# Expert slots loaded in five transfers per batch, two PSUM banks per product, scatters moved into the chains' order

### What is the reference?

```python
scores = jax.nn.softmax(xf @ gate_w.T, axis=-1)          # xf: 2048 x 128, E = 8
expert_weights, expert_indices = jax.lax.top_k(scores, K) # K = 2
expert_weights = expert_weights / jnp.sum(expert_weights, axis=-1, keepdims=True)
...
for e in range(E):                                        # w1, w3: 8 x 352 x 128
    m = (flat_idx == e)[:, None]
    xe = jnp.where(m, x_rep, 0.0)
    h = jax.nn.silu(xe @ w1[e].T) * (xe @ w3[e].T)
    out = h @ w2[e].T
    y = y + jnp.where(m, out, 0.0)
y = jnp.sum(y.reshape(T, K, -1) * expert_weights[..., None], axis=1)
...
return x + y                                              # residual, in the caller
```

### What does the change do?

- A batch's 23 tiles are loaded into SBUF by five transfers (3, 5, 5, 5, 5 tiles), each batch into its own buffer, laid over buffers of the chains. Batch 1's transfers are issued after tile 13 of batch 0 has been stored.
- The two up products and the turned hidden rows have two PSUM banks each instead of one. PE turns tile n + 2 (was n + 1), and does so after the hidden rows' turn. ACT copies the turned x two tiles ahead, after the hidden rows' copy. The ring of result tiles has 4 members instead of 3.
- Batch 0's scatter stands on POOL in the chains' slot list, behind chunk 3's last rstd; batch 1's behind the list.
- START of the chunks is (0, 4, 10, 14), was (0, 6, 12, 18).
- The zeroes for the slots are written in turn 14 of the attention, not at the start of the tail.
- The attention's turns 1 to 13 are written out instead of looped.
- The combine waits for each token tile's two gathers alone, and the output leaves in eight transfers instead of four.

```diff
@@ steady (all engines of the attention)
         do_pair(Pair(0, 0), first=True)
-        with eng.Fori(0, 4) as i:
-            for r in range(1, 4):
-                do_pair(Pair(i, r))
-        do_pair(Pair(0, 13))
+        for n in range(1, 14):
+            do_pair(Pair(0, n))
         do_pair(Pair(0, 14), left=1)
         do_pair(Pair(0, 15), left=0)
@@ attention, sync
+                if p.n == 14:
+                    sp.wait_ge(zero_ready, 1)
+                    for h in range(2):
+                        sp.dma_start(XSD[h].rearrange("(n p) d -> p n d", p=128),
+                                     ZERO[:].rearrange("p (o d) -> p o d", o=1).to_broadcast([128, SLOT_TILES, D])
+                                     ).then_inc(zeroed, 16)
@@
-START = (0, 6, 12, 18)
+START = (0, 4, 10, 14)
+X_GROUPS = ((0, 3), (3, 8), (8, 13), (13, 18), (18, 23))
+RING_Y = 4
@@ tail, buffers
-    U_PS, V_PS, X_PS, H_PS, Y_PS = BANK[0:5]
+    U_PS, V_PS, H_PS, X_PS, Y_PS = BANK[0:2], BANK[2:4], BANK[4:6], BANK[6], BANK[7]
-    COMBINE = 14
+    COMBINE, SECOND_IN = 14, 13
@@ tail, sync
-        def tile_in(h, k):
-            if k == 0:
-                sp.wait_ge(slots_out[h], 16 * 2 * HALF)
-            n = h * SLOT_TILES + k
-            if n >= 3:
-                sp.wait_ge(s["xt_psum"], n - 2)
-            sp.dma_start(XS[:, n % 3, :], XSD[h][128 * k:128 * k + 128, :]).then_inc(x_in[n % 3], 16)
+        def tiles_in(h):
+            sp.wait_ge(slots_out[h], 16 * 2 * HALF)
+            for n, (k0, k1) in enumerate(X_GROUPS):
+                sp.dma_start(XS[h][:, k0:k1, :], XSD[h][128 * k0:128 * k1, :].rearrange("(k p) d -> p k d", p=128)
+                             ).then_inc(x_in[n], 16)
...
-        for h in range(2):
-            for k in range(3):
-                tile_in(h, k)
-            for k in range(SLOT_TILES):
-                if k + 3 < SLOT_TILES:
-                    tile_in(h, k + 3)
-                tile_out(h, k)
+        tiles_in(0)
+        for n in range(2 * SLOT_TILES):
+            tile_out(n)
+            if n == SECOND_IN:
+                tiles_in(1)
+            if n == SLOT_TILES + COMBINE + 2:
+                half_out(0)
@@ tail, gpsimd
                 if k == AT["rstd5"]:
                     rstd(c, 3)
+                    if c == CH - 1:
+                        scatter(0)
...
-        for h in range(2):
-            scatter(h)
+        scatter(1)
@@ tail, tensor
             turned(first)
+            turned(first + 1)
             for k in range(SLOT_TILES + 2):
...
                     up(n, experts[k])
-                if k + 1 < SLOT_TILES:
-                    turned(n + 1)
                 if 1 <= k <= SLOT_TILES:
                     hidden_turned(n - 1)
+                if k + 2 < SLOT_TILES:
+                    turned(n + 2)
                 if k >= 2:
                     down(n - 2, experts[k - 2])
@@ tail, vector
         def combine(h):
-            dve.wait_ge(y_in[h], 16 * 2 * HALF)
...
+            for n in range(HALF):
+                i = HALF * h + n
+                dve.wait_ge(y_in[n], 32 * h + 32)
+                own.mark(V.scalar_tensor_tensor(X[:, i, :], YG[:, n, 0, :], RW[:, i:i + 1], X[:, i, :], ALU.mult, ALU.add))
+                own.settle()
+                ins = V.scalar_tensor_tensor(X[:, i, :], YG[:, n, 1, :], EW[:, i:i + 1], X[:, i, :], ALU.mult, ALU.add)
```

More of the change, by code:

```diff
@@ L133, in context_in, with attention_block @@
                  bass.AP(CD.tensor, at + DH * S, [[VW * S, H], [1, S]])).then_inc(ctx_in, 16)
-def attention_block(nc, ctx, io, X, XT, XN, CT, CD, ID, later_loads, loaded, bv_added, ctx_out, ctx_in):
+def attention_block(nc, ctx, io, X, XT, XN, CT, CD, ZERO, XSD, ID, later_loads, loaded, bv_added, zeroed,
+                    ctx_out, ctx_in):
     (x, Wq, bq, Wk, bk, Wv, bv, rel, ident_d, flip_d, sel_d, rows_d) = io
@@ L195, in attention_block @@
     ops_in = [sem(f"ops_in{n}") for n in range(3)]
+    zero_ready = sem("zero_ready")
     LOADS = 2 * (3 + 4 + 1) + 4
@@ L344, in do_pair @@
             else:
-                if p.r == 13:
+                if p.n == 13:
                     for n in range(3):
@@ L357, in _ @@
         pool.memset(MHALF[:], -0.5).then_inc(s["half_ready"], 1)
+        pool.memset(ZERO[:], 0.0).then_inc(zero_ready, 1)
         pool.memset(STEPS[:, 3:5, :], 0.0).then_inc(s["steps_ready"], 1)
@@ L768, in tail_weights, with tail_block @@
     return t, loads
-def tail_block(nc, ctx, t, n_loads, loaded, ident, X, XT, XN_ALL, CT, CD, bv_added, ctx_out, ctx_in, out):
+def tail_block(nc, ctx, t, n_loads, loaded, ident, X, XT, XN_ALL, CT, CD, XSD, zeroed, bv_added, ctx_out, ctx_in, out):
     def sb(name, shape, dt=F32):
@@ L780, in tail_block @@
              "xn4 t4 h2t up_hid hid l2_psum xm t5 xmt logits gap gap_tanh weights mix_w l1_w b1_psum "
-             "b1_sum ones zeros zeroed gamma angle cosine e12 ranks te "
+             "b1_sum ones gamma angle cosine e12 ranks te "
              "xt_psum xst u_psum v_up silu hm hm_t hmt y_psum ys own_a").split()
@@ L788, in tail_block @@
     slots_out, pos_ready = (sems(n, 2) for n in ("slots_out", "pos_ready"))
-    x_in, y_out = (sems(n, 3) for n in ("x_in", "y_out"))
-    y_in, stored = sems("y_in", 2), sems("stored", 2)
+    x_in, y_out = sems("x_in", len(X_GROUPS)), sems("y_out", RING_Y)
+    y_in, stored = sems("y_in", HALF), sems("stored", 2)
     ve_ready, rstd_ready, nb_ready = (sems(n, CH) for n in ("ve", "rstd", "nb"))
-    XSD = [nc.dram_tensor(f"slots_x{h}", (SLOT_TILES * 128, D), F32, kind="Internal").ap() for h in range(2)]
     YD = [nc.dram_tensor(f"slots_y{h}", (SLOT_TILES * 128, D), F32, kind="Internal").ap() for h in range(2)]
@@ L796, in per_chunk @@
         return [sb(f"{name}{c}", shape) for c in range(CH)]
-    X1, X2, XN, KR, KA, TH, U, A, HH, Y = (per_chunk(n, [128, 4, D]) for n in
-                                           ("x1", "x2", "xn", "kr", "ka", "th", "u", "a", "hh", "y"))
+    FIRST = per_chunk("chunk", [128, 6, 4, D])
+    X1, X2, XN, KR, KA, TH = ([FIRST[c][:, n] for c in range(CH)] for n in range(6))
+    U, A, HH, Y = (per_chunk(n, [128, 4, D]) for n in ("u", "a", "hh", "y"))
+    XS = [FIRST[2 * h][:].rearrange("p a g d -> p (a g) d") for h in range(2)]
     XNT = per_chunk("xnt", [128, 513])
@@ L807, in tail_block @@
                                                              ("rstd", [128, 2, 4]), ("nb", [128, 2, 4])))
-    MHALF, ZERO = sb("mhalf", [128, 8]), sb("zero", [128, D])
+    MHALF = sb("mhalf", [128, 8])
     R1W, R2W, K1W, K2W, L1W = t["r"], sb("r_prev", [D, D]), t["k"], sb("k_prev", [D, D]), t["l1"]
@@ L823, in tail_block @@
     TE = [sb(f"te{h}", [128, SLOT_TILES], U32) for h in range(2)]
-    XS, XST = sb("xs", [128, 3, 128]), sb("xst", [128, 2, 128])
-    SU, HM, HMT, YS = sb("su", [128, 2, HID]), sb("hm", [128, 2, 384]), sb("hmt", [128, 2, 384]), sb("ys", [128, 3, D])
+    XST, YS = sb("xst", [128, 2, 128]), sb("ys", [128, RING_Y, D])
+    SU, HM, HMT = sb("su", [128, 2, HID]), sb("hm", [128, 2, 384]), sb("hmt", [128, 2, 384])
     YG = XT[:].rearrange("p (i n d) -> p i n d", n=2, d=D)
@@ L832, in tail_block @@
     GROUPS = range(4)
-    LAST_TILE = SLOT_TILES - 1
-    COMBINE = 14
+    COMBINE, SECOND_IN = 14, 13
     def wide(row):
@@ L858, in _ @@
         context_in(sp, 1, XT, XN_ALL, CD, ctx_in)
-        sp.wait_ge(s["zeros"], 1)
-        for h in range(2):
-            sp.dma_start(XSD[h].rearrange("(n p) d -> p n d", p=128),
-                         ZERO[:].rearrange("p (o d) -> p o d", o=1).to_broadcast([128, SLOT_TILES, D])
-                         ).then_inc(s["zeroed"], 16)
-        def tile_in(h, k):
-            if k == 0:
-                sp.wait_ge(slots_out[h], 16 * 2 * HALF)
-            n = h * SLOT_TILES + k
-            if n >= 3:
-                sp.wait_ge(s["xt_psum"], n - 2)
-            sp.dma_start(XS[:, n % 3, :], XSD[h][128 * k:128 * k + 128, :]).then_inc(x_in[n % 3], 16)
@@ L873, in tile_out @@
-        def tile_out(h, k):
-            n = h * SLOT_TILES + k
+        def tiles_in(h):
[3 more added lines that the diff above has]
+                             ).then_inc(x_in[n], 16)
+        def tile_out(n):
+            h, k = divmod(n, SLOT_TILES)
             sp.wait_ge(s["ys"], n + 1)
-            sp.dma_start(YD[h][128 * k:128 * k + 128, :], YS[:, n % 3, :]).then_inc(y_out[n % 3], 16)
+            sp.dma_start(YD[h][128 * k:128 * k + 128, :], YS[:, n % RING_Y, :]).then_inc(y_out[n % RING_Y], 16)
@@ L878, in half_out @@
         def half_out(h):
-            for c in (2 * h, 2 * h + 1):
-                sp.wait_ge(s["weights"], CH + c + 1)
-                sp.dma_start(out_v[:, 4 * c:4 * c + 4, :], X[:, 4 * c:4 * c + 4, :]).then_inc(stored[h], 16)
-        for h in range(2):
-            for k in range(3):
-                tile_in(h, k)
-            for k in range(SLOT_TILES):
-                if k + 3 < SLOT_TILES:
-                    tile_in(h, k + 3)
-                tile_out(h, k)
```

(88 more changed lines are left out.)

### What did one profiled run look like?

How to read it: one execution, slowest core, us unless ns; L and a number is a source line. 1 busy time by engine, 2 the same in 40 slices (tenths; PEclk the granted TensorE clock), 3 DMA queues, 4 the chain that set the end, 5 groups by cost and what they waited for, 6 DMA issues and landing times. The chain is left out here.

```text
span 874.0 us, 14411 instructions
## 1 busy us (share of the span) xinstructions
PE 640.5 (73%) x4084; PEld 284.0 (32%) x4084; DVE 494.1 (57%) x1601; ACT 431.7 (49%) x812; POOL 133.6 (15%) x171
## 2 busy tenths in 40 slices
PE   5387499989998998999999575684347667367640
PEld 2132123323222232333222353454134445245430
DVE  7569388988888987988950578434101211023212
ACT  4133377777776776777777357542013222123210
POOL 3058000000000000000000133214720003300024
PEclk9576799999999999999999698896569998699985
DMA  5505822211122222012300500000211111111112
GB/s 116 138 13 174 200 52 53 48 38 31 47 48 49 51 51 52 28 41 44 71 5 4 168 1 1 0 1 21 67 33 34 34 31 48 46 34 30 49 38 59
DMA packets 74653, 44.78 MB, mean 51 GB/s; under 512 B 37040, under 2 KB 66848, under 8 KB 74302
## 3 DMA queue, kind: packets, MB, share of 16 engines
q1 hardware_dynamic: 70704, 33.85, 15.7%
q0 software_dynamic: 3472, 9.73, 4.0%
q10 hardware_dynamic: 418, 0.54, 0.3%
HBM read 29.86 MB, written 14.11 MB: 50 GB/s over the span
## 5 line engine op out<-in xcount | busy, mean ns | idle before, releaser
L464 ACT ACTIVATE sb_probs<-psB 128x128 f32<-128x128 f32 (+7 forms) x256 | 165.9, 654 | 113.3 <-PE psB L559 112.0
L689 DVE TENSOR_REDUCE sb_max_parts<-psA 128x1 f32<-128x512 f32 x256 | 176.4, 689 | 72.1 <-PE psA L537 69.9
L537 PE MATMUL psA<-sb_k_operand,sb_q_operand 53*128 53x512 bf16 x512 | 175.2, 405 | 40.2 <-DMA sb_bias_table_parts<-bias_parts 25.5
L548 PE MATMUL psB<-sb_q_operand,sb_k_operand 53*128 53x512 bf16 x512 | 158.7, 391 | 14.8 <-ACT sb_probs L466 14.3
L466 ACT ACTIVATE sb_probs<-psB,sb_far_bias 128x896 f32<-128x896 f32 (+6 forms) x224 | 154.7, 691 | 0.0
L574 PE MATMUL psV<-sb_probs,sb_v_operand 128*32 128x512 f32 x1024 | 139.9, 619 | 0.2 <-ACT sb_probs L464 0.2
L694 DVE TENSOR_REDUCE sb_max_parts<-psA 128x1 f32<-128x352 f32 (+1 forms) x256 | 132.9, 519 | 0.1
L559 PE MATMUL psB<-sb_bias_table_parts,sb_flip_b 128*128 128x160 bf16 (+2 forms) x864 | 99.1, 230 | 0.0
L559 PEld LDWEIGHTS psB<-sb_bias_table_parts,sb_flip_b 128*128 128x128 bf16 x864 | 51.4, 98 | 91.0 <-issue 91.0
L1389 DVE TENSOR_TENSOR t_hm<-t_su,bank 128x352 f32<-128x352 f32 x46 | 24.0, 521 | 98.4 <-PE bank L1157 58.4
L695 DVE CUSTOM_DVE_ANT_0 sb_band_scores<-psA,sb_bias_tables 128x160 f32<-128x160 f32 (+1 forms) x256 | 79.6, 311 | 0.0
(11 more groups left out here) (226 smaller groups left out, 714.5 us busy)
## 6 DMA issues: line engine op xcount, KB each, us to landing
sb_bias_table_parts<-bias_parts SPq DMA_DIRECT2D x16, 192.0 KB
slots_x<-t_zero SPq DMA_DIRECT2D x2, 1472.0 KB, 10.1
t_xs<-slots_x SPq DMA_DIRECT2D x46, 64.0 KB
slots_y<-t_ys SPq DMA_DIRECT2D x46, 64.0 KB, 1.5
sb_k_operand<-k_parts SPq DMA_DIRECT2D x30, 96.0 KB
sb_k_operand<-k_parts SPq DMA_DIRECT2D x90, 32.0 KB
wt_w<-in_w POOLq DMA_DIRECT2D x2, 1408.0 KB, 9.6
sb_bias_tables<-bias_vectors SPq DMA_DIRECT2D x16, 128.0 KB
```

The source lines that it names most:

```text
L464: ins = nc.scalar.activation(out[:, 0:edge], scores[:, 0:edge], ACT.Exp)
L537: nc.tensor.matmul(PA[slot % 3][:], QO[64 * a:64 * a + ROWS, p.set, 128 * qb:128 * qb + 128], KO[64 * a:64 * a + ROWS, p.set, at:at + 512] ...
L548: nc.tensor.matmul(PB[:, 1024 * a + lo:1024 * a + lo + 512], KO[64 * a:64 * a + ROWS, p.set, 128 * kb:128 * kb + 128], QO[64 * a:64 * a + ...
L689: nc.vector.tensor_reduce(mx[:, 0:1], score_bank(t, 0)[:], AX.X, ALU.max).then_inc(s["a_used"], 1)
```

### How fast was the old version?

| what | value |
|---|---|
| median of 3 runs | 874.49 us (871.68 to 886.34) |
| profiled execution | 876.16 us, span 874.0 us |
| PE / PEld busy | 640.5 us (73%) / 284.0 us (32%) |
| DVE / ACT / POOL busy | 494.1 (57%) / 431.7 (49%) / 133.6 us (15%) |
| PE busy in 40 to 480 us, a full window of 8 us | 7.7 to 8.0 us |
| PE busy in windows 184:192, 256:264, 336:344 (8 us each) | 6.63, 6.55, 6.18 us |
| DMA share and PE busy in 488:496 (8 us) | 0.88, 1.77 us |
| POOL waits for DVE's variances (L1239, L1242) in 486:600 | 58.3 and 12.7 us |
| first indirect DMA of batch 0's scatter starts | 601.33 us |
| 16 gathers or scatters of one batch | one starts every 1.25 to 1.27 us |

### Did it help?

New time over old: 0.904, so faster.

The changed kernel takes 791.47 us (median of 10 runs, 786.4 to 800.42) where the kernel before took 875.46 us beside it (870.13 to 886.34). The ratio is 0.904, with a 95% interval of 0.900 to 0.908.

What follows compares the result with a forecast made beforehand. The tile loop, late in it the next tile's load, was taken to bound the kernel from 622 to 843 us. Savings of 56, 12, 3, 4, 5 and 2 sum to 82 us: 874 - 82 = 792 us, range 768 to 816.

Steps and rivals of the forecast that it cites:

- 56 us for a faster pace: Tile loop: some 40 of 46 tiles go from the slow pace to about 2.5 us each, saving 56 us.
- 12 us for shorter stalls: Tile loop beside POOL's scatter of batch 1 and gather of batch 0: 12 of some 25 us extra saved.
- The cause given for the old pace: Late tile loop: the next tile's load, 1.81 us, issues only when a ring place is free; turns 3.93 us apart.
- Two banks for each product: Tile loop: two banks per product, with a batch in SBUF, give about 2.5 us a tile; no separate size.
- That PE stands in part of these stretches with its tiles at hand: Tile loop beside POOL's scatter and gather: the part where PE has its tiles and still stands should stay; unsized.
- The end, 3 us: After the last gather lands at 866.6 us: a combine by token tile saves 3 us.
- The written-out turns, 4 us: Attention: loop joints, each short of 1 to 1.5 us of PE, give 4 us.
- The chains' overlap, 5 us: Chains: they overlap more, but POOL's waits there are latency of a chain; 5 us saved.
- the zeroes, 2 us: Start of the tail: the zero writes leave this busy place, saving 2 us.

### Why was the prediction right, and where it was not?

The prediction was 792 us (768 to 816) and 791.47 us were measured. The sum came out, in part by luck: the cause given for the slow pace was wrong, and several terms missed in ways that cancel. The main cause of the gain is the order of the transfers in SP's list: with nothing changed in the kernel before but the loads issued ahead of the stores, it took 809.42 us, some 63 of the 84 us gained.

**The tile loop, 56 us for a faster pace and 12 us for shorter stalls expected: 69.2 us in the traces (262.90 to 193.67 us from first scatter to last gather).** That the two add up so well is luck. The pace was put at 2.5 us a tile and came out at 2.29, so 40 tiles gain 40 x (3.93 - 2.29) = 66 us, 10 more than the term had. The 12 us for the stalls beside POOL's indirect transfers were not gained at all. The turns of x around them start at (us):

| kernel | batch 1's scatter | batch 0's gathers |
|---|---|---|
| before | 633.37, 649.47, 654.46 | 741.39, 756.42, 761.51 |
| changed | 628.85, 639.20, 644.13 | 701.70, 713.37, 722.29 |

Before, these four steps took 41.2 us, 25.5 more than four tiles at 3.93 us; after, 35.9 us, 26.7 more than four tiles at 2.29 us. And a new gap came up, where DVE combines batch 0 (5.2 us without a hidden product).

**The cause given for the old pace failed: "Its load is issued only when a ring place is free".** The place was free long before. In the rows below, the load at 834.50 us fills the place that PE's turn at 822.91 had read, so it went out 11.3 us after the place was free. What held it was the order of SP's list. SP takes its list in order, and the load of tile k + 4 stood behind the store of tile k, which waits until that tile's result is copied. So every round had product, copy, store issue, load and turn in a row. PE's turn from the timeline of the kernel before, then its chain of waits (start, us, what):

```profile
822.91 0.33 PE L1147 MATMUL bank<-sb_ident,t_xs 128*128 128x128 f32 x1 [0.99 <-DMA t_xs<-slots_x]
...
833.11 0.68 PE bank L1174 x6
...
833.82 0.30 DVE t_ys L1395
...
834.14 0.32 SPq L876
834.46 0.04 issue
834.50 1.84 DMA t_xs<-slots_x
```

L876 is the store; the load goes out right behind it. When in the kernel before only the stores were moved three tiles back in that list, so that loads went first, it took 809.42 us, a ratio of 0.926 (0.921 to 0.932) to the kernel before, and tiles ran at 2.29 us. When in the changed kernel single loads were put behind stores again, it took 851.42 us at 3.7 to 3.9 us a tile. The five large transfers stand ahead of the stores of their batch (batch 1's behind the store of tile 13, nine tiles early); that they are large isn't needed, as single loads of 64 KB in the right order kept the same pace. The Trainium skill has the rule in "DMA: Bandwidth & Descriptors", section "Anatomy of one DMA — SWDGE (gpsimd) path": any semaphore wait happens on the issuing sequencer before dispatch, not in the DMA engines. The trace agrees: the load starts 0.04 us after the store's issue ends.

**Two banks for each product were counted as part of the pace.** They have no part in it: with one bank each the kernel took 795.97 us, with the pace unchanged at 2.29 us. The trace of the kernel before had told it in effect, as its up products for two tiles at hand started 2.39 us apart (740.11 and 742.50) with one bank.

**That PE stands in part of these stretches with its tiles at hand, and that this would stay: right.** It was all of it that stayed. With batch 0's gathers left out the kernel took 777.18 us in one run, and PE was busy for 18.3 of 20 us early in batch 1's tiles, where the changed kernel had 16.0 of 30 beside the gathers.

**The end, 3 us: 3.3 measured** (9.77 to 6.43 us from the last gather's issue to the end).

**The written-out turns, 4 us: right on the medians.** With the loops put back the kernel took 795.83 us, 4.4 us more. The joints themselves cost more: near the end of the attention that kernel was 6.5 us behind one with the turns written out (457.77 against 451.27 us), and a lower clock then cut the lead to 3.7 us (the chains began at 482.75 against 479.07). The prediction's price for a joint, 1 to 1.5 us, was taken against full windows of 7.7 to 8.0 us of PE. The trace before has 7.06 to 8.00 us in windows at full clock without a joint (from 112 to 480 us), so a single window prices a joint only roughly. The Trainium skill says in "Runtime: NRT & Kernel Launch", section "Instruction fetch mechanics", that a taken branch out of the fetched window stalls until its target is fetched. The traces agree as far as they go: PE loses 1.8 to 1.9 us in an 80 us window that holds a joint. That it is the fetch, they don't show.

**The chains' overlap, 5 us, and the zeroes, 2 us: over-sized.** The stretch from first reciprocal to first scatter went from 111.53 to 109.47 us, 2.1 us less where 7 were expected. With the zeroes put back into the tail it took 109.53 us, so they gave nothing. The 2.1 us are left for the chunks' new starts and the scatter's new place; neither was tried alone.

**The earlier start of the chains is for the most part no gain of the change.** In the profiled executions the chains began at 489.80 us in the kernel before and at 479.07 in a changed kernel with the turns written out, 10.7 us earlier. The turns are 3.7 of these. The other 7 us lie between the kernel before and the changed kernel with its loops put back, whose attention differs only by the zero writes, and those gave nothing. The medians leave nothing of them, so they are put down to the spread of two executions. The profiled one of the kernel before took 876.16 us, 4.0 more than the median of its seven runs beside these experiments (872.14), and that of the kernel with loops 792.84, 3.0 less than its median. The medians are 76.3 us apart, and the stretches behind the first reciprocal alone make up 76.4 us (0.7 + 72.3 + 3.3). Part of the spread is PE's clock. Up to 480 us three windows of the kernel before have it at 0.79; the kernel with loops has one such, the last line:

```profile
264.00:272.00 8.00, 6.95 (x47) 2.00 (x45) 6.42 (x20) 5.45 (x11) 0.00 (x0) 0.79 0.45 106
336.00:344.00 8.00, 6.18 (x37) 1.48 (x33) 5.01 (x16) 3.59 (x7) 0.00 (x0) 0.79 0.26 71
464.00:472.00 8.00, 7.86 (x50) 2.13 (x50) 0.00 (x0) 4.62 (x9) 0.00 (x0) 0.79 0.04 9
...
184.00:192.00 8.00, 6.43 (x41) 1.86 (x39) 5.60 (x17) 4.42 (x9) 0.00 (x0) 0.79 0.26 76
```

### What carries over to other kernels?

An engine that issues transfers is a queue in program order: a load for later work that stands behind a store's wait comes as late as that result, however many ring places are free. That order alone was worth some 63 of 872 us here. Look in the chain of waits for a store's issue right ahead of a load, and put loads ahead of it before buffers or banks are added (another queue for the loads may do too; it was not tried here). Once such a wait is gone, work that was hidden in it (here a combine on DVE) shows as a gap of its own.

### What did the runs show of the hardware?

While POOL issues a row of indirect transfers (one every 1.25 us), ACT and DVE can stand idle for 5 to 10 us (ACT 5.92 and DVE 10.04 us during batch 0's gathers), marked as remote in the trace. Not always: in this window of the changed kernel, during batch 0's scatter, DVE (3rd number) ran 26 instructions beside POOL's four:

```profile
604.00:608.00 4.00, 0.48 (x9) 0.42 (x9) 3.22 (x26) 0.20 (x1) 2.96 (x4) 0.50 0.14 49
```

The Trainium skill, "SBUF — State Buffer", section "SBUF: two separate sides", has one port pair that DVE and GpSimd share and says that ACT never waits on anyone. ACT's own waits of 5.92 us and DVE's work in the window above speak for another cause here than that pair; no run isolates it.

The granted clock differs from one execution to the next with the same attention code. Windows of the changed kernel, then of the one with single loads put behind stores:

```profile
456.00:464.00 8.00, 8.00 (x37) 1.63 (x31) 0.00 (x0) 3.44 (x6) 0.00 (x0) 0.50 0.00 1
464.00:472.00 8.00, 8.00 (x32) 1.57 (x31) 0.00 (x0) 3.52 (x6) 0.00 (x0) 0.50 0.00 0
```

```profile
456.00:464.00 8.00, 8.00 (x54) 2.23 (x53) 0.00 (x0) 4.59 (x8) 0.00 (x0) 0.84 0.00 1
464.00:472.00 8.00, 7.78 (x56) 2.14 (x58) 0.00 (x0) 6.42 (x10) 0.00 (x0) 1.00 0.00 0
```

PE had been busy for 7.1 to 8.0 of every 8 us from 104 to 448 us, and for 6.9 in 448:456, where the clock first fell in both (0.68 and 0.74). In the one execution it then ran at 1.2 GHz (0.50) to about 480 us, in the other it was back at 2.4 GHz (1.00) by 464. The chains began 9.4 us later in the first (488.43 against 479.07 us). That may be much of the spread from 786.4 to 800.42 us; over those two whole runs the clock was 0.879 and 0.866.
